# The setup of a fused attention and FFN kernel, reordered: input loaded first, weight transposes behind the first projections

## The chip, the cores and the metric

The kernel runs on one core of one Trainium2 chip. The metric is device time in microseconds (us). The kernel before takes 1523.02 us, the median of three runs (1521.12 to 1525.32).

## The reference

The input holds 8 sequences of 512 tokens and 128 channels, in float32. One layer is computed, with two attentions and a mixture of four experts:

```python
# first half: z = layernorm(x); 16 heads of 8 channels, no mask
x = x + _L0_attn_ref(_layernorm(x), ...)   # z + softmax(q k^T / SCALING) v @ w_proj + b_proj, q, k, v from norm(z) @ w_qkv
# second half: y = layernorm(x)
h = _rms(y, n1_w); q = _rms(heads(wq), qn_w); k = _rms(heads(wk), kn_w); v = heads(wv)
y = y + attention(q, k, v, causal) @ wo.T  # 32 of 128 channels of the update set to 0
xf = _rms(y, n2_w)
moe = sum of wts[:, e] * expert_e(xf)      # the top 2 of 4 experts by softmax(xf @ gate_w.T)
x = x + (y + moe)
```

The weights of the second half are used transposed (`@ wq.T` and so on), and they lie in memory the other way round.

## The kernel before

Each engine has its own program, written out by hand; the engines meet at semaphores. The work is cut into tasks (`("stats", 0)`, `("qk", 1)`, `("rows", 0, "q", 1)`, `("score", 0, 5)`), and `slots()` writes one list of tasks that all engines walk in the same order; each engine issues its part of a task and passes over tasks in which it has none. The second task field is the layer (0 is the first attention, 1 the causal one). The first slot of the list holds the preparation of sequence 0 and its first attention; the third slot is a loop of six passes in which the second half of one sequence runs beside the first half of the next.

What concerns this change happens before the first attention scores:

- SP issues all loads: the first attention's weights (`wqkv_raw`) and small vectors first, then 22 other weight loads, and the input `x` of sequence 0 last. All weight loads count on one semaphore, `w_loaded`, and 26 of them are awaited together (`W_LOADS`) by PE and ACT.
- POOL writes the identity and the masks, then zeroes the big operand buffers `q_tok[0]`, `k_t[0]`, `v_one[0]`, `q_tok[1]`, `k_t[1]`, `v_one[1]` and `k_tok` (L565 to L571). Only behind these does it take its part of the tasks.
- PE transposes the 31 blocks of 128 x 128 weights of the second half (L972) into the two PSUM buffers `wide`, eight at a time; ACT and DVE copy them to `wt` in turn (L634, L733). Then PE builds the router's weights and three small vectors in `turn` (L974, L975), which DVE copies.
- Then the tasks begin. `stats` 0 and 1: DVE takes means and variances of `x` and of `z` (L760, L763), POOL computes `rstd` (L577, L593), and `apply` on DVE normalises (L772). `norm_t` transposes the result on PE, `qk` and `v` are the projections (L1033, L1043), read by ACT (L655, L662). `part1`, `part2` and `parts_in_rows` split q and k into three bfloat16 parts that lie side by side in `q_tok` and `k_tok` (DVE, then ACT for q and POOL for k: L615 to L617). `rows` transposes them on PE (L1060), half the heads at a time, into `wide`; DVE copies q (L834), and DVE and ACT copy k (L836, L681). Then come the score tiles (L1076), each reduced by DVE to a row maximum (L846).

A `wide` buffer is filled again only when its readers have counted on `wide_free`. PE issues strictly in the order of its program, so a fill that waits holds up all that stands behind it.

The task list of the start, as it was:

```python
start = ([("stats", 0), ("apply", 0), ("stats", 1), ("apply", 1), ("norm_t", 0), ("qk", 0), ("v", 0), ("part1", 0),
          ("part2", 0), ("parts_in_rows", 0), ("res1",), ("rows", 0, "q", 0), ("rows", 0, "q", 1), ("rows", 0, "k", 0),
          ("rows", 0, "k", 1)] + tiles_of(0, 0, AHEAD) + [("max_rows", 0, 0)])
```

## Time and profile before

| | before |
|---|---|
| median of the runs | 1523.02 us |
| span of the profiled execution, first to last instruction | 1529.5 us |
| PE busy | 1221.3 us, 80% |
| DVE busy | 1005.2 us, 66% |
| ACT busy | 790.5 us, 52% |
| POOL busy | 189.4 us, 12% |
| first slice of 40 (38 us): PE, DVE, ACT, POOL | 1, 1, 1, 8 tenths busy |

The page of the profile gives the span of one execution, and no time beside it; the span is 6.5 us longer than the median of the runs. The slices of the page show the setup: in the first one only POOL is busy, in every later slice PE is at 5 tenths or more. One digit of PEclk stands for the granted TensorE clock in tenths of full speed.

### The profile page before, as it was taken

How to read it: one execution, taken by the hardware profiler on the slowest of the kernel's cores; microseconds unless marked ns; L12 is line 12 of the kernel's file. 1: busy time of each engine (PE TensorE's matmuls, PEld its weight loads, DVE VectorE, ACT ScalarE, POOL GpSimd, SP SyncE). 2: the span in 40 equal slices, each digit the busy share in tenths (PEclk: the TensorE clock that was granted, in tenths of full speed). 3: DMA queues.
4: the chain of work that ended last, by engine and by line, in shares of the span. 5: the costliest groups of instructions: out<-in, count | busy, mean ns of one | idle time of the engine just before them, and what ended most of it. 6: DMA issues, size and time to landing. Idle time of an engine off the chain costs nothing.

```text
span 1529.5 us, 24767 instructions
## 1 busy us (share of the span) xinstructions
PE 1221.3 (80%) x8370; PEld 612.5 (40%) x8370; DVE 1005.2 (66%) x2361; ACT 790.5 (52%) x916; POOL 189.4 (12%) x239
## 2 busy tenths in 40 slices
PE   1795689888787897878977887878978789878877
PEld 1333234433443434524444344434335244454544
DVE  1675878786487847786567865877467875754522
ACT  1274275546454683647545574546736476453252
POOL 8103001210030100210012100301002010110000
PEclk8599799989998999989999899989999899978688
DMA  2000000000000000000000000000000000000000
GB/s 67 8 1 8 0 1 1 9 0 1 9 1 8 1 1 9 8 1 1 1 9 8 1 1 9 8 1 1 1 9 1 1 1 1 8 1 1 7 1 7
DMA packets 12652, 8.19 MB, mean 5 GB/s; under 512 B 1129, under 2 KB 12526, under 8 KB 12526
## 3 DMA queue, kind: packets, MB, share of 16 engines
q1 hardware_dynamic: 12526, 6.50, 1.5%
q8 instruction: 81, 1.33, 0.4%
q14 instruction: 45, 0.37, 0.1%
HBM read 4.40 MB, written 2.10 MB: 4 GB/s over the span
## 4 chain that ended last, share of the span: by engine, by line
PE 41%; DVE 23%; issue 19%; ACT 8%; DVEq 6%; POOL 3%; POOLq 0%; DMA 0%; ACTq 0%
DVE neg_max L846 10%; PE score L1076 9%; PE pv L1118 7%; PE wide L1157 7%; DVEq L745 6%; PE wide L1103 5%; PE score L1169 4%; ACT probs L697 3%; PE turn L984 2%; ACT k_t L681 2%; PE wide L1060 1%; DVE x L947 1%; PE score L1079 1%; ACT room L719 1%; DVE bn L760 1%
## 5 line engine op out<-in xcount | busy, mean ns | idle before, releaser
L846 DVE TENSOR_REDUCE neg_max<-score 128x1 f32<-128x512 f32 (+3 forms) x1024 | 562.6, 586 | 239.4 <-PE score L1079 162.8
L697 ACT ACTIVATE probs<-wide 128x1024 f32<-128x1024 f32 (+3 forms) x512 | 430.9, 863 | 372.2 <-PE wide L1103 197.1
L1076 PE MATMUL score<-k_t,q_t 128*128 128x512 bf16 (+3 forms) x1024 | 369.1, 377 | 173.6 <-DVE neg_max L846 119.7
L1076 PEld LDWEIGHTS score<-k_t,q_t 128*128 128x128 bf16 x1024 | 100.8, 100 | 502.0 <-DVE neg_max L846 348.6
L1103 PE MATMUL wide<-q_t,k_t 128*128 128x512 bf16 (+3 forms) x1024 | 283.4, 349 | 15.4 <-ACT probs L697 6.4
L1118 PE MATMUL pv<-probs,v_one 128*32 128x512 f32 (+3 forms) x2048 | 241.8, 545 | 1.0 <-ACT probs L697 0.8
L1103 PEld LDWEIGHTS wide<-q_t,k_t 128*128 128x128 bf16 x1024 | 97.0, 100 | 97.4 <-ACT probs L697 29.1
L687 ACT ACTIVATE q_t<-turn 128x1024 bf16<-128x1024 bf16 x64 | 65.4, 1022 | 95.7 <-PE turn L1090 95.6
L1079 PE MATMUL score<-mask_qk,id_b 128*128 128x128 bf16 x512 | 113.1, 226 | 0.0
L1106 PE MATMUL wide<-mask_kq,id_b 128*128 128x128 bf16 x512 | 105.1, 226 | 0.0
L1157 PE MATMUL wide<-att_t,wt 128*128 128x512 f32 x144 | 76.0, 669 | 12.0 <-ACT k_t L681 6.8
L577 POOL TENSOR_TENSOR ms<-mv,eps 128x4 f32<-128x4 f32 x24 | 4.8, 199 | 634.2 <-DVE mv L763 634.2
L719 ACT ACTIVATE room<-wide 128x1024 f32<-128x1024 f32 x48 | 49.1, 1023 | 58.4 <-PE wide L1157 57.9
L947 DVE SCALAR_TENSOR_TENSOR x<-score,wts,x 128x96 f32<-128x96 f32 x128 | 40.7, 318 | 53.7 <-PE score L1169 45.2
L1118 PEld LDWEIGHTS pv<-probs,v_one 128*32 128x32 f32 x2048 | 41.3, 110 | 70.1 <-issue 62.1
L1169 PE MATMUL score<-wt,room 128*128 128x96 f32 x512 | 65.9, 290 | 3.4 <-ACT room L719 1.8
L1169 PEld LDWEIGHTS score<-wt,room 128*128 128x128 f32 x512 | 63.7, 205 | 6.7 <-DVE neg_max L846 3.6
L681 ACT ACTIVATE k_t<-wide 64x2048 bf16<-64x2048 bf16 x32 | 59.5, 1867 | 11.8 <-PE wide L1060 11.8
L615 POOL TENSOR_TENSOR k_tok<-rest,part 128x512 bf16<-128x512 f32 x16 | 18.4, 1152 | 379.5 <-DVE part L821 379.5
L1157 PE MATMUL wide<-room,wt 128*128 128x512 f32 x128 | 58.3, 598 | 5.8 <-ACT probs L697 3.8
L703 ACT ACTIVATE o_t<-pv 128x512 f32<-128x512 f32 x64 | 38.2, 597 | 42.3 <-PE pv L1118 42.1
L1079 PEld LDWEIGHTS score<-mask_qk,id_b 128*128 128x128 bf16 x512 | 51.6, 101 | 9.3 <-issue 5.6
(156 smaller groups left out, 1408.5 us busy)
## 6 DMA issues: line engine op xcount, KB each, us to landing
x<-in_L_attn_z_dram SPq DMA_DIRECT2D x8, 256.0 KB, 2.9
out_dram<-x SPq DMA_DIRECT2D x8, 256.0 KB, 2.3
room<-in_L_ffn_e_l_dram SPq DMA_DIRECT2D x2, 256.0 KB
room<-in_L_ffn_e_up_dram SPq DMA_DIRECT2D x2, 128.0 KB
room<-in_L_ffn_e_w_dram SPq DMA_DIRECT2D x2, 128.0 KB
room<-in_L_ffn_e_l_dram SPq DMA_DIRECT2D x2, 128.0 KB
room<-in_L_ffn_e_down_dram SPq DMA_DIRECT2D x2, 128.0 KB
room<-in_L_attn_w_qkv_dram SPq DMA_DIRECT2D x1, 192.0 KB
```

The source lines that it names most:

```text
L681: nc.scalar.activation(flat(k_t[layer][0:ROWS, 0, 4 * half:4 * half + 4, :]), flat(wide[buf][0:ROWS, :, :]).bitcast(BF16), ACT.Copy).then_ ...
L687: nc.scalar.activation(flat(q_t[layer][:, 2 * g:2 * g + 2, :]), turn[:, :].bitcast(BF16), ACT.Copy).then_inc(turn_free, 1)
L697: nc.scalar.activation(probs[:, i % RING, 2 * half:2 * half + 2, c0:], wide[buf][:, :, c0:], ACT.Exp).then_inc(wide_free[buf], 1)
L745: dve.drain()
L846: nc.vector.tensor_reduce(neg_max[:, layer, qb, h:h + 1], score[buf][:, 0:width], AX.X, ALU.max, negate=True).then_inc(score_free, 1)
L1076: ins = nc.tensor.matmul(score[buf][:, 0:width], q_t[layer][:, h // 2, P * qb:P * (qb + 1)], k_t[layer][:, h % 2, h // 2, 0:width], start= ...
L1079: ins = nc.tensor.matmul(score[buf][:, P * qb:width], id_b[:, :], mask_qk[:, :], start=False, stop=True)
L1103: ins = nc.tensor.matmul(wide[buf][:, k, c0:], k_t[layer][:, k, pair, P * kb:P * (kb + 1)], q_t[layer][:, pair, c0:], start=True, stop=not ...
L1106: ins = nc.tensor.matmul(wide[buf][:, k, c0:c0 + P], id_b[:, :], mask_kq[:, :], start=False, stop=True)
L1118: ins = nc.tensor.matmul(pv[32 * j:32 * j + 32, c0:], v_one[layer][:, kb, GROUP * g + j, :], probs[:, i % RING, j, c0:], start=(kb == 0), ...
L1157: ins = nc.tensor.matmul(wide[buf][:, a, :], wt[:, at + len(srcs) * a + k, :], moving, start=(k == 0), stop=(k == len(srcs) - 1))
L1169: ins = nc.tensor.matmul(score[buf][:, OUTC * e:OUTC * (e + 1)], hid[source][:, a, P * k:P * (k + 1)], wt[:, at + a, KEPT:], start=(a == 0 ...
```

## The change

Nothing is computed otherwise; work is moved.

- SP loads `x` first, then `wqkv_raw` and the two vectors of the first attention, on a semaphore of their own (`qkv_loaded`); the other 23 loads follow.
- The transposes of the 31 weight blocks become four tasks `weights` 0 to 3 (8, 8, 8 and 7 blocks), and the router's part a task `gate`. Tasks 0, 1 and `gate` stand behind `part2`, tasks 2 and 3 behind the last `rows`. All four are copied by ACT.
- `q_tok[0]` and `k_tok` are zeroed by DVE; `v_one[0]` by POOL before its tasks; `k_t[0]` by POOL behind the second `rstd`; `q_tok[1]`, `k_t[1]` and `v_one[1]` by POOL behind `res1`, which now stands behind `weights` 3.
- PE waits for two counts of `consts` before its first task, for a third before the first score, and for a fourth before the second attention's `qk`.

```diff
-SETUP_FILLS = {"wide": (NWT + 7) // 8, "score": 2, "turn": 1, "pv": 0, "step": 0}
+W_FILLS = (NWT + 7) // 8
+SETUP_FILLS = {"wide": 0, "score": 2, "turn": 0, "pv": 0, "step": 0}
 FILLS = {
-    "wide": ("qk", "v", "rows", "shifted", "expert"),
+    "wide": ("qk", "v", "rows", "shifted", "expert", "weights"),
     "score": ("score", "project", "down"),
-    "turn": ("norm_t", "max_rows", "group_out", "att_t", "router"),
+    "turn": ("norm_t", "max_rows", "group_out", "att_t", "router", "gate"),
     "pv": ("values",),
...
     start = ([("stats", 0), ("apply", 0), ("stats", 1), ("apply", 1), ("norm_t", 0), ("qk", 0), ("v", 0), ("part1", 0),
-              ("part2", 0), ("parts_in_rows", 0), ("res1",), ("rows", 0, "q", 0), ("rows", 0, "q", 1), ("rows", 0, "k", 0),
-              ("rows", 0, "k", 1)] + tiles_of(0, 0, AHEAD) + [("max_rows", 0, 0)])
+              ("part2", 0), ("weights", 0), ("weights", 1), ("gate",), ("parts_in_rows", 0), ("rows", 0, "q", 0),
+              ("rows", 0, "q", 1), ("rows", 0, "k", 0), ("rows", 0, "k", 1), ("weights", 2), ("weights", 3), ("res1",)]
+             + tiles_of(0, 0, AHEAD) + [("max_rows", 0, 0)])
     out, before, done = [], SETUP_FILLS, {}
...
         w_loaded = sem("w_loaded")
+        qkv_loaded = sem("qkv_loaded")
         x_loaded = sem("x_loaded")
...
         consts = sem("consts")
-        w_ready = sem("w_ready")
+        qkv_ready = sem("qkv_ready")
+        bias_ready = sem("bias_ready")
...
-            load(wqkv_raw, t["L0_attn_w_qkv"])
+            src = t["L0_attn_z"].rearrange("b (t p) d -> b p t d", p=P)
+            dst = out.rearrange("b (t p) d -> b p t d", p=P)
+            sp.dma_start(x[:, :, :], src[0]).then_inc(x_loaded, 16)
+            sp.dma_start(wqkv_raw, t["L0_attn_w_qkv"]).then_inc(qkv_loaded, 16)
             for i, name in enumerate(("ln_scale", "ln_bias")):
-                load(cols[:, i:i + 1], t[f"L0_attn_{name}"].rearrange("(p a) -> p a", a=1))
+                sp.dma_start(cols[:, i:i + 1], t[f"L0_attn_{name}"].rearrange("(p a) -> p a", a=1)).then_inc(qkv_loaded, 16)
             for i, name in enumerate(("n1_w", "n2_w")):
...
                 load(stage[:, at:at + 2, :].rearrange("p k c -> p (k c)"), t[f"L0_ffn_{name}"])
-            src = t["L0_attn_z"].rearrange("b (t p) d -> b p t d", p=P)
-            dst = out.rearrange("b (t p) d -> b p t d", p=P)
-            sp.dma_start(x[:, :, :], src[0]).then_inc(x_loaded, 16)
             for s in range(SEQS):
...
             nc.gpsimd.tensor_copy(mask_kq[:, :], mask_f[:, 1, :]).then_inc(consts, 1)
-            for i in range(2):
-                nc.gpsimd.memset(q_tok[i][:, :, :, :], 0.0)
-                nc.gpsimd.memset(k_t[i][:, :, :, :], 0.0)
-                nc.gpsimd.memset(v_one[i][:, :, :, :], 0.0)
-            link(nc.gpsimd.memset(k_tok[:, :, :, :], 0.0))
-            for i in range(2):
-                nc.gpsimd.memset(v_one[i][:, :, :, HD:HD + 1], 1.0)
-            nc.gpsimd.memset(k_tok[:, :, :, MAX_ROW:MAX_ROW + 2], 1.0).then_inc(consts, 1)
             nc.gpsimd.memset(credit[:, 1:2], 0.0).then_inc(out_stored, 16)
-            pool.wait_ge(w_ready, 3)
+            link(nc.gpsimd.memset(v_one[0][:, :, :, :], 0.0))
+            nc.gpsimd.memset(v_one[0][:, :, :, HD:HD + 1], 1.0).then_inc(consts, 1)
...
                     nc.gpsimd.tensor_tensor(rstd[w][:, :], ms[w][:, :], eps[:, 2, :], ALU.pow).then_inc(rstd_ready[w], 1)
+                    if w == 1 and now.first_seq():
+                        nc.gpsimd.memset(k_t[0][:, :, :, :], 0.0).then_inc(consts, 1)
                 elif name == "res1":
...
                     pool.wait_ge(n_ready[0], now.seq(1, 1))
+                    if now.first_seq():
+                        pool.wait_ge(bias_ready, 1)
                     add(res1[:, :, :], x[:, :, :], z[:, :, :])
...
                     add(res1[:, :, :], res1[:, :, :], b_proj[:, :].unsqueeze(1).broadcast_to([P, BLOCKS, D])).then_inc(res1_ready, 1)
+                    if now.first_seq():
+                        nc.gpsimd.memset(q_tok[1][:, :, :, :], 0.0)
+                        nc.gpsimd.memset(k_t[1][:, :, :, :], 0.0)
+                        link(nc.gpsimd.memset(v_one[1][:, :, :, :], 0.0))
+                        nc.gpsimd.memset(v_one[1][:, :, :, HD:HD + 1], 1.0).then_inc(consts, 1)
                 elif name == "keep_y":
...
         def _(act):
-            act.wait_ge(w_loaded, 16 * W_LOADS)
+            act.wait_ge(qkv_loaded, 16 * QKV_LOADS)
             raw = wqkv_raw.rearrange("p (n j) -> p j n", j=3)
             nc.scalar.activation(wqkv1[:, 0, :], raw[:, 0, :], ACT.Copy, scale=SCALE)
-            nc.scalar.activation(wqkv1[:, 1:3, :], raw[:, 1:3, :], ACT.Copy).then_inc(w_ready, 1)
-            for u in range(0, W_SETUP, 2):
-                act.wait_ge(wide_full, u + 1)
-                nc.scalar.activation(wt[:, 8 * u:8 * u + 8, :].rearrange("p (a c) n -> p a (c n)", a=2),
-                                     wide[0][:, :, :], ACT.Copy).then_inc(wide_free[0], 1)
+            nc.scalar.activation(wqkv1[:, 1:3, :], raw[:, 1:3, :], ACT.Copy).then_inc(qkv_ready, 1)
...
                     nc.scalar.activation(v_one[layer][:, :, :, 0:HD], wide[buf][:, 0, :].rearrange("p (t h d) -> p t h d", h=HEADS, d=HD),
+                                         ACT.Copy).then_inc(wide_free[buf], 1)
+                elif name == "weights":
+                    u = args[0]
+                    buf, full, _, _ = wide_of(now)
+                    n = min(8, NWT - 8 * u)
+                    act.wait_ge(wide_full, full)
+                    nc.scalar.activation(flat(wt[:, 8 * u:8 * u + n, :]), flat(wide[buf][:, :, :])[:, 0:n * P],
                                          ACT.Copy).then_inc(wide_free[buf], 1)
...
             nc.vector.memset(credit[:, 2:3], 0.0).then_inc(score_full, 2)
-            for u in range(1, W_SETUP, 2):
-                dve.wait_ge(wide_full, u + 1)
-                m = min(8, NWT - 8 * u)
-                nc.vector.tensor_copy(wt[:, 8 * u:8 * u + m, :].rearrange("p a n -> p (a n)"),
-                                      wide[1][:, :, :].rearrange("p a n -> p (a n)")[:, 0:m * P]).then_inc(wide_free[1], 1)
-            dve.wait_ge(turn_full, 1)
-            nc.vector.tensor_copy(gate_t[:, :], turn[:, 0:EXPERTS])
-            nc.vector.tensor_copy(b_proj[:, :], turn[:, 128:256]).then_inc(w_ready, 1)
-            rows = turn[:, 256:256 + 2 * HD].rearrange("p (a d) -> p a d", a=2)
-            nc.vector.tensor_copy(qk_w[:, 1, :], rows[:, 1, :])
-            nc.vector.tensor_scalar(qk_w[:, 0, :], rows[:, 0, :], SCALE, None, ALU.mult).then_inc(turn_free, 1)
-            nc.vector.memset(lgc[:, :, :], 0.0).then_inc(w_ready, 1)
+            nc.vector.memset(q_tok[0][:, :, :, :], 0.0)
+            nc.vector.memset(k_tok[:, :, :, :], 0.0)
+            nc.vector.memset(lgc[:, :, :], 0.0)
...
                         ins.then_inc({1: n_ready[0], 2: y_ready, 3: n_ready[1], 4: n_ready[2]}[w], 1)
+                elif name == "gate":
+                    dve.wait_ge(turn_full, turn_of(now)[0])
+                    nc.vector.tensor_copy(gate_t[:, :], turn[:, 0:EXPERTS])
+                    nc.vector.tensor_copy(b_proj[:, :], turn[:, 128:256]).then_inc(bias_ready, 1)
+                    rows = turn[:, 256:256 + 2 * HD].rearrange("p (a d) -> p a d", a=2)
+                    nc.vector.tensor_copy(qk_w[:, 1, :], rows[:, 1, :])
+                    nc.vector.tensor_scalar(qk_w[:, 0, :], rows[:, 0, :], SCALE, None, ALU.mult).then_inc(turn_free, 1)
+                    nc.vector.memset(k_tok[:, :, :, MAX_ROW:MAX_ROW + 2], 1.0)
                 elif name == "head_rms":
...
-            pe.wait_ge(w_loaded, 16 * W_LOADS)
-            pe.wait_ge(consts, 1)
-            for u in range(W_SETUP):
-                if u >= 2:
-                    pe.wait_ge(wide_free[u % 2], u // 2)
-                for k in range(8 * u, min(8 * u + 8, NWT)):
-                    ins = nc.tensor.transpose(wide[u % 2][:, k % 8 // 4, k % 4 * P:k % 4 * P + P], stage[:, k, :], id_f[:, :])
-                ins.then_inc(wide_full, 1)
-            nc.tensor.transpose(turn[:, 0:EXPERTS], gate_raw[:, :], id_f[0:EXPERTS, 0:EXPERTS])
-            nc.tensor.matmul(turn[:, 128:128 + D + 2 * HD], ones_row[:, :], row[:, :], start=True, stop=True).then_inc(turn_full, 1)
-            pe.wait_ge(w_ready, 3)
             pe.wait_ge(consts, 2)
...
                     turn_read(now, ("norm_t", layer))
+                    if now.first_seq():
+                        pe.wait_ge(consts, 4) if layer else pe.wait_ge(qkv_ready, 1)
+                        if layer:
+                            written(now, *(("weights", u) for u in range(W_FILLS)))
+                            turn_read(now, ("gate",))
                     buf = wide_wait(now)
...
                     ins.then_inc(wide_full, 1)
+                elif name == "weights":
+                    u = args[0]
+                    if u == 0:
+                        pe.wait_ge(w_loaded, 16 * W_LOADS)
+                    buf = wide_wait(now)
+                    for k in range(8 * u, min(8 * u + 8, NWT)):
+                        ins = nc.tensor.transpose(wide[buf][:, k % 8 // 4, k % 4 * P:k % 4 * P + P], stage[:, k, :], id_f[:, :])
+                    ins.then_inc(wide_full, 1)
+                elif name == "gate":
+                    pe.wait_ge(turn_free, turn_of(now)[1])
+                    nc.tensor.transpose(turn[:, 0:EXPERTS], gate_raw[:, :], id_f[0:EXPERTS, 0:EXPERTS])
+                    nc.tensor.matmul(turn[:, 128:128 + D + 2 * HD], ones_row[:, :], row[:, :], start=True, stop=True).then_inc(turn_full, 1)
                 elif name == "rows":
...
+                        if now.first_seq() and not layer:
+                            pe.wait_ge(consts, 3)
                         written(now, ("rows", layer, "k", 1), ("rows", layer, "q", 1))
```

PE's program up to the first maxima; `wide<-id_f,room` are the weight transposes, `turn<-room` the gate. Before:

```order
L972 MATMUL wide<-id_f,room 128x128 x31
L974 MATMUL turn<-id_f,room 128x4
L975 MATMUL turn<-room 128x144
L984 MATMUL turn<-id_f,n 128x128 x4
L1033 MATMUL wide<-wqkv,n_t 128x256 x4
L1043 MATMUL wide<-wqkv,n_t 128x128 x4
L1060 MATMUL wide<-id_b,q_tok 128x128 x32
L1060 MATMUL wide<-id_b,k_tok 128x128 x32
L1076 MATMUL score<-k_t,q_t 128x512 x22
```

And PE's program now:

```order
L962 MATMUL turn<-id_f,n 128x128 x4
L1017 MATMUL wide<-wqkv,n_t 128x256 x4
L1027 MATMUL wide<-wqkv,n_t 128x128 x4
L1037 MATMUL wide<-id_f,room 128x128 x16
L1042 MATMUL turn<-id_f,room 128x4
L1043 MATMUL turn<-room 128x144
L1058 MATMUL wide<-id_b,q_tok 128x128 x32
L1058 MATMUL wide<-id_b,k_tok 128x128 x32
L1037 MATMUL wide<-id_f,room 128x128 x15
L1076 MATMUL score<-k_t,q_t 128x512 x22
```

Sixteen transposes have moved between the projections and the q rows, and fifteen stand directly ahead of the first score.

POOL's program from the masks to the first task work of the second sequence. Before:

```order
L563 CAST mask_kq<-room 128x128
L565 MEMSET q_tok 128x4096
L566 MEMSET k_t 128x8192
L567 MEMSET v_one 128x2048
L565 MEMSET q_tok 128x4096
L566 MEMSET k_t 128x8192
L567 MEMSET v_one 128x2048
L568 MEMSET k_tok 128x4096
L570 MEMSET v_one 128x64
```

And POOL's program now, from the same place:

```order
L546 CAST mask_kq<-room 128x128
L547 MEMSET credit 128x1
L548 MEMSET v_one 128x2048
L549 MEMSET v_one 128x64
L552 TENSOR_TENSOR ms<-mv,eps 128x4
L568 TENSOR_TENSOR rstd<-ms,eps 128x4
L552 TENSOR_TENSOR ms<-mv,eps 128x4
L568 TENSOR_TENSOR rstd<-ms,eps 128x4
L570 MEMSET k_t 128x8192
L600 TENSOR_TENSOR k_tok<-rest,part 128x64x8
L601 COPY k_tok<-part 128x64x3x8
```

One of seven big memsets is left ahead of POOL's first `rstd`, and the zeroing of `k_t[0]` now stands directly behind the second one.

## Rows read from the trace of the kernel before

**Rows 1.** Waits before 60 us: engine, line waited for: us in total, times, longest.

```profile
DVE z L772 <- POOL rstd L593: 8.8, 1, 8.8
```

**Rows 2.** Timeline, POOL before 32 us: start, us, engine, line, operation.

```profile
3.71 3.52 POOL L565 MEMSET q_tok<- 128x4096 bf16 x1
...
7.16 6.93 POOL L566 MEMSET k_t<- 128x8192 bf16 x1
14.03 1.81 POOL L567 MEMSET v_one<- 128x2048 f32 x1
...
31.84 0.20 POOL L577 TENSOR_TENSOR ms<-mv,eps 128x4 f32<-128x4 f32 x1
```

**Rows 3.** Timeline of the setup on DVE, PE and ACT.

```profile
0.92 0.06 DVE L729 MEMSET credit<- 128x1 f32 x1
...
15.56 4.51 PE L972 MATMUL wide<-id_f,room 128*128 128x128 f32 x24 [15.56 <-DMA room<-in_L_ffn_e_out_dram]
...
20.11 1.02 ACT L634 ACTIVATE wt<-wide 128x1024 f32<-128x1024 f32 x1 [1.52 <-PE wide L972]
20.52 0.98 PE L972 MATMUL wide<-id_f,room 128*128 128x128 f32 x7 [0.45 <-DVE wt L733]
...
23.16 0.87 DVE L760 BATCH_NORM_STATS2 bn<-x 128x6 f32<-128x128 f32 x4
24.10 0.38 DVE L763 BATCH_NORM_AGGREGATE mv<-bn 128x2 f32<-128x6 f32 x4
```

**Rows 4.** Groups by line and shape before 60 us, DVE's memsets: busy, mean ns.

```profile
L824 DVE MEMSET q_tok<- 128x64 uint32 x1 | 0.1, 112 | 0.0
...
L741 DVE MEMSET lgc<- 128x16 f32 x1 | 0.1, 72 | 0.0
```

**Rows 5.** DMA issues before 60 us, the input: count, KB, us to landing.

```profile
x<-in_L_attn_z_dram SPq DMA_DIRECT2D x2, 256.0 KB, 3.3
```

**Rows 6.** Timeline from the second variance to the first score.

```profile
36.17 1.01 POOL L593 TENSOR_TENSOR rstd<-ms,eps 128x4 f32<-128x4 f32 x1
...
46.08 0.60 ACT L662 ACTIVATE v_one<-wide 128x512 f32<-128x512 f32 x1 [0.69 <-PE wide L1043]
...
48.24 1.06 ACT L672 ACTIVATE q_tok<-part 128x1024 bf16<-128x1024 bf16 x1 [1.56 <-DVE part L821]
...
50.82 3.59 PE L1060 MATMUL wide<-id_b,q_tok 128*128 128x128 bf16 x32 [4.77 <-ACT q_tok L674]
...
53.67 1.27 POOL L577 TENSOR_TENSOR res<-res,b_proj 128x512 f32<-128x512 f32 x1
...
54.20 3.09 PE L1060 MATMUL wide<-id_b,k_tok 128*128 128x128 bf16 x32
...
56.16 3.63 ACT L681 ACTIVATE k_t<-wide 64x2048 bf16<-64x2048 bf16 x2 [5.39 <-PE wide L1060]
...
59.89 0.52 PE L1076 MATMUL score<-k_t,q_t 128*128 128x512 bf16 x1 [2.60 <-issue]
```

**Rows 7.** Three lines of DVE's TENSOR_SCALAR: ns min/median/max, first and last start.

```profile
L775 DVE TENSOR_SCALAR n<-y_new,rstd x32: 273/1058/1481, 141.7 to 1335.9; 128x128 f32<-128x128 f32 x32
...
L772 DVE TENSOR_SCALAR n<-z,mv,rstd x32: 336/341/347, 37.2 to 1150.3; 128x128 f32<-128x128 f32 x32
...
L789 DVE TENSOR_SCALAR hsum<-hsum x8: 226/226/228, 160.4 to 1349.1; 128x128 f32<-128x128 f32 x8
```

**Rows 8.** Timeline, POOL and DVE from 141.59 us.

```profile
141.59 1.15 POOL L615 TENSOR_TENSOR k_tok<-rest,part 128x512 bf16<-128x512 f32 x1
141.66 4.78 DVE L775 TENSOR_SCALAR n<-y_new,rstd 128x128 f32<-128x128 f32 x4 [1.24 <-POOL rstd L593]
```

**Rows 9.** Windows view, one stretch: us, busy PE, PEld, DVE, ACT, POOL; PEclk; DMA.

```profile
52.00:56.00 4.00, 4.00 (x40) 4.00 (x39) 2.45 (x2) 0.00 (x0) 2.79 (x3) 0.50 0.00 0
```

**Rows 10.** Timeline, PE on the k rows of the second sequence.

```profile
147.72 2.18 PE L1060 MATMUL wide<-id_b,k_tok 128*128 128x128 bf16 x32 [0.57 <-DVE q_t L834]
```

**Rows 11.** Span and mean granted clock.

```profile
core 0: 1529.5 us, clock 0.915
```

More of the change, by code:

```diff
@@ L285, in slots @@
         for task in order:
-            done[task] = done.get(task, 0) + times
+            done[task] = done.get(task, 0) + times * (SEQS if task[0] in ("weights", "gate") else 1)
         out.append(slot)
@@ L479, in flat @@
             return a.rearrange("p a n -> p (a n)")
-        W_LOADS = 26
-        W_SETUP = SETUP_FILLS["wide"]
+        QKV_LOADS = 3
+        W_LOADS = 26 - QKV_LOADS
         block = ctx.enter_context(nc.Block())
```

## The prediction

> **What bounds the kernel now.** I read the slices of the page first: in the first 38 us only POOL is busy, and from then on the pattern of PE, DVE and ACT repeats. The change touches only what comes before the first score, so the question is which wait ends last there. The waits view before 60 us has DVE waiting 8.8 us for the first `rstd` [rows 1]. DVE had its statistics of `x` ready at 24.10 + 0.38 = 24.5 us [rows 3], but POOL starts on them only at 31.84: it is zeroing buffers without a pause from 3.71 on, two of them for 6.93 us each [rows 2]. The weight transposes, which wait for the last load until 15.56 us and end at 21.5 [rows 3], are hidden behind POOL and bound nothing.
>
> From 31.84 everything is one chain: `rstd`, `apply`, `stats`, the second `rstd` at 36.17, transposes and projections until 46.05, the split parts, the q and k rows, and the first score at 59.89 [rows 6]. That is 28.05 us, and what is put into this chain counts in full. Behind the first score the order of all engines is as before, so I take a shift of the first score as a shift of the end.
>
> **The change part by part.**
>
> *POOL starts earlier.* In the changed program POOL reaches its first `rstd` after 3.71 us of preamble, one `v_one` of 1.81 us [rows 2], and half a us for a small memset and two short waits: about 6.0 us. DVE must be ready too. It starts at 0.98 [rows 3] and now zeroes two buffers, as 2048 words of four bytes each. The trace has no large memset on DVE. Its small ones take 112 ns for 64 words and 72 ns for 16, so 0.83 ns a word [rows 4], which gives 1.76 us for each large one. The bounds: at the least nothing; at the most the 3.52 us that POOL takes for the same buffer [rows 2]. I take 1.76. DVE is free at 0.98 + 3.5 + 0.1 = 4.6 us. The input, now the first load, lands 3.3 us after its issue when the queue is empty [rows 5], so at about 4.1. Statistics take 24.48 - 23.16 = 1.32 us [rows 3]: ready at 5.9, and POOL starts at 6.1 instead of 31.84. Term: **-25.7 us** (bounds -25.8, and -22.3 where a memset takes 3.52).
>
> The Trainium skill says, in "VectorE: DVE Perf Modes", section "Zero memsets can be issued as uint32 (trn2)", that a memset takes one cycle an element and that zeroes over 2-byte elements can be issued four bytes at a time. At the 0.96 GHz of that page this is 2.1 us a buffer; the term would be -25.0.
>
> *The zeroing of `k_t[0]` collides with `apply` 1.* It stands directly behind the second `rstd` on POOL, at 6.1 + 36.17 + 1.01 - 31.84 = 11.45 us, and lasts 6.93 us. At the same moment DVE starts the four TENSOR_SCALAR of `apply` 1. By its program POOL has no one waiting for this memset for a long time, so at first sight it is free. But the trace has one place of the same build: at 141.59 POOL goes from a `rstd` straight into L615 and further operations, and DVE's four TENSOR_SCALAR of L775, released by that `rstd`, take 4.78 us [rows 8], although one of them takes 273 ns at best (median 1058, [rows 7]). They end one by one with POOL's operations. So DVE can be locked out by POOL for a whole operation. Is L772 such an operation? It never meets a busy POOL in this trace. Its 341 ns are 68 more than the 273 of L775, and L775's are 47 more than the 226 of L789, over the same 128 elements [rows 7]. L789 has constants for scalars, L775 one scalar read per partition, L772 two. A step of 50 to 70 ns for each scalar read explains all three with one kind of operation; that L772 runs at half rate and reads its second scalar free would explain it too, but less simply. I take it that L772 is locked out: the first of the four ends with the memset at 18.4, three more follow at 0.28 us, so `apply` 1 ends at 19.35 instead of 12.65. Term: **+6.7 us** (bounds 0 and +6.9).
>
> This collision is also what the Trainium skill gives, in "SBUF — State Buffer", section "Who interferes with whom": a VectorE tensor_scalar in a mode that uses two ports and a GpSimd instruction exclude each other, and the second to issue waits until the first has finished. The trace agrees for L775. The rule names no exception for a GpSimd memset, which only writes; no row here shows one beside such an operation.
>
> *`weights` 0 and 1 ahead of the q rows.* PE waits for all 23 loads there. They land at 15.56 in the trace before [rows 3], and PE comes to the place at about 46.05 - 25.7 + 6.7 = 27 us: 11 us of cover, and us for us a loss without it. PE itself is idle from 46.05 to 50.82 [rows 6] and hides the transposes. ACT is not idle enough: after `v` (ends 46.68) it had 1.56 us until `parts_in_rows` at 48.24 [rows 6]. Now the first eight transposes take some 1.4 us (24 took 4.51 [rows 3]), then two copies of 1.02 [rows 3], the second behind its own transposes: 46.05 + 1.4 + 2.05 + 0.1 = 49.6. The q rows start **+1.4 us** later (bounds 0, +2.0). The gate's copies on DVE lie between `part2` and the q rows, where DVE waits; before, they fitted between the last transposes (21.5) and the statistics at 23.16 [rows 3], so without that cover they cost 1.6 us at most.
>
> *`weights` 2 and 3 ahead of the first score.* The eight of task 2 run while ACT copies the second half of k, which ends at 59.79 [rows 6]. Task 3 needs the very buffer that this copy frees, and the first score stands behind it on PE. Seven transposes took 0.98 us [rows 3], a little more at the lower clock: **+1.2 us** (bounds 1.0, 2.5). ACT's two copies then fall into time when it waits for the first maxima.
>
> *PE's clock.* In 52 to 56 us, the rows of q and k, the granted clock is 0.50, that is 1.2 GHz [rows 9], after PE had nothing to do. Sixteen k transposes there held ACT's copy back for 56.16 - 54.20 = 1.96 us [rows 6]. In the second sequence, at 147.72, all 32 take 2.18 us instead of 3.09 [rows 6, 10]. The moved transposes now keep PE busy shortly before. Half a batch of q and half a batch of k are on the path: up to -1.8, nothing if the clock falls anyway. I take **-1.0 us**.
>
> *POOL's second batch* behind `res1` is 3.52 + 6.93 + 1.81 + 0.2 = 12.5 us. On the old time axis `res1` ends at 54.94 [rows 6], so the batch ends near 67.5. DVE's copies and maxima there read PSUM, and L772 is not among them; its first cast from SBUF follows the sixteenth maximum, and sixteen scores of 0.52 us from 59.89 on [rows 6] end after 68.2 at the earliest. Cost nothing; without that margin up to 6.9 us.
>
> Sum: -25.7 + 6.7 + 1.4 + 1.2 - 1.0 = -17.4 us. Against the profiled span of 1529.5 that is 1512.1; the runs lie 6.5 below the span, so against their median of 1523.0 it is **1505.6 us**.
>
> **The rivals.**
>
> 1. *No collision.* L772 runs in a mode that needs no port of POOL, or a memset does not exclude it. For it: half rate with a second scalar read free gives the 341 ns as well. Then the term +6.7 falls away: -24.1, **1498.9 us**.
> 2. *The input or `consts` comes late.* If the first load lands with all the others, at 15.6, POOL starts at 17.0 instead of 6.1, and of the gain 10.9 us are lost: -6.5, **1516.5 us**. Against it: 3.3 us from issue to landing [rows 5], and DMA queues that have nothing else in them yet.
> 3. *Slower: the clock of the loop.* PE's mean granted clock is 0.915 [rows 11], so (1 - 0.915) / 0.5 = 17% of the span, 260 us, is at the lower level. If the shifted start leads the six passes into longer low stretches, each us there costs up to half a us where PE binds. To eat 17.4 us and more it must add 35 us of low clock, and 50 us to reach **1531 us**; from 17% to 19% the gain is gone. Nothing in the order of the loop has changed, so I see no cause.
>
> **How the numbers follow.** The forecast gets 0.58, rival 1 gets 0.34, rival 2 gets 0.05, rival 3 gets 0.03. The time is the forecast's, 1505.6 us, its own range 1502 to 1509. With rival 1 in it (1498.9, less up to 2 for the clock) and the upper bounds of the memsets and of the ACT term, the range is 1496.5 to 1509.5. A measurement of this kernel can tell a change of about 0.3%, 4.6 us. Forecast and rival 1 are far beyond, rival 2 by 1.9 us, part of it within: faster 0.95, the same 0.03, slower 0.02.
>
> **What would show each step.** POOL's first `ms` at 6 us, and DVE's two memsets of 1.8 us each, or the first term is wrong. The four L752 of `n` (L772 now) taking 7.8 us together, with the first one near 6.9, or rival 1 holds and they take 1.1. ACT's `parts_in_rows` about 3 us behind the end of its copy of `v`, and seven transposes between ACT's last `k_t` and the first score. The first score at 42.5 us with the collision, 35.8 without. The distance from the first score to the end should be the same as before within 3 us; if it is not, the shift was not carried through, and the reason lies in the loop.

## The result and the profile after

The changed kernel takes 1508.62 us (median of 4 runs, 1500.37 to 1509.5), the kernel before 1524.17 us beside it (4 runs, 1521.12 to 1531.24). The ratio is 0.9885, with a 95% interval of 0.9851 to 0.992. The forecast was 1505.6 us, with a range of 1496.5 to 1509.5, and 0.95 on faster. The whole interval of the ratio lies below 1, so the kernel is faster, by a little over 1%.

The span of the profiled execution fell from 1529.5 us [rows 11] to this, with the mean granted clock behind it:

```profile
core 0: 1507.8 us, clock 0.925
```

The first score moved from 59.89 [rows 6] to 40.87 us, that is by 19.0, and the stretch behind it from 1469.6 to 1466.9. The timeline of the changed kernel up to the first score (start, us, engine, line, operation, in brackets the idle time before it and what ended it):

```profile
1.37 1.76 DVE L719 MEMSET q_tok<- 128x2048 uint32 x1 [0.39 <-issue]
...
3.51 1.76 DVE L720 MEMSET k_tok<- 128x2048 uint32 x1 [0.38 <-issue]
...
3.76 1.81 POOL L548 MEMSET v_one<- 128x2048 f32 x1
...
5.37 0.87 DVE L740 BATCH_NORM_STATS2 bn<-x 128x6 f32<-128x128 f32 x4
...
6.79 0.20 POOL L552 TENSOR_TENSOR ms<-mv,eps 128x4 f32<-128x4 f32 x1 [0.94 <-DVE mv L743]
...
12.09 6.93 POOL L570 MEMSET k_t<- 128x8192 bf16 x1
12.17 7.49 DVE L752 TENSOR_SCALAR n<-z,mv,rstd 128x128 f32<-128x128 f32 x4 [1.47 <-POOL rstd L568]
...
19.77 1.09 PE L962 MATMUL turn<-id_f,n 128*128 128x128 f32 x4 [19.77 <-DVE n L752]
...
28.38 0.69 DVE L810 CAST part<-rest 128x1024 bf16<-128x1024 f32 x1
...
29.34 1.06 ACT L661 ACTIVATE q_tok<-part 128x1024 bf16<-128x1024 bf16 x1
...
31.91 3.42 PE L1058 MATMUL wide<-id_b,q_tok 128*128 128x128 bf16 x32 [3.06 <-ACT q_tok L663]
...
36.30 3.63 ACT L670 ACTIVATE k_t<-wide 64x2048 bf16<-64x2048 bf16 x2 [4.44 <-PE wide L1058]
...
40.08 0.96 PE L1037 MATMUL wide<-id_f,room 128*128 128x128 f32 x7 [0.70 <-ACT k_t L670]
...
40.87 0.59 PE L1076 MATMUL score<-k_t,q_t 128*128 128x512 bf16 x2
```

Read it against rows 2, 3 and 6. POOL's first `ms` starts at 6.79 instead of 31.84. The zeroing of `k_t[0]` (L570) and DVE's second normalisation (L752) start within 0.08 us of each other, and PE gets its operand only at 19.77. From there the chain is the old one, with two batches of weight transposes in it.

The L752 of `n` in the view of that line, those of all sequences together (ns min/median/max, first and last start), beside the same instruction for `z`:

```profile
L752 DVE TENSOR_SCALAR z<-x,mv,rstd x32: 336/342/347, 8.2 to 1125.8; 128x128 f32<-128x128 f32 x32
L752 DVE TENSOR_SCALAR n<-z,mv,rstd x32: 328/341/6918, 12.2 to 1131.8; 128x128 f32<-128x128 f32 x32
```

The longest of 32 lasts 6918 ns where the median is 341. Before, all 32 had lain within 336 to 347 ns [rows 7]. The same view of 12 to 20 us has the four of the first sequence alone:

```profile
L752 DVE TENSOR_SCALAR n<-z,mv,rstd x4: 328/3528/6918, 12.2 to 19.3; 128x128 f32<-128x128 f32 x4
```

A median of 3528 between a least of 328 and a longest of 6918 says that two of the four are long and two short: DVE takes in the second while the first is still held, and both rows last nearly as long as the memset. Two narrow windows of the timeline show how they go through:

```profile
12.17 6.99 DVE L752 TENSOR_SCALAR n<-z,mv,rstd 128x128 f32<-128x128 f32 x2 [1.47 <-POOL rstd L568]
...
19.08 0.58 DVE L752 TENSOR_SCALAR n<-z,mv,rstd 128x128 f32<-128x128 f32 x2
```

The memset ends at 19.02. The first two end within 0.14 us behind that, far less than 341 ns each, as if most of their work had been done by then; what exactly was held back no row shows. The other two then run normally. The waits view of the first 45 us (total, times, longest) shows what this does to the engines around it: DVE's 8.8 us for the first `rstd` [rows 1] are 1.5, and PE now has its longest wait on the held instruction.

```profile
PE turn L962 <- DVE n L752: 19.8, 1, 19.8
...
DVE z L752 <- POOL rstd L568: 1.5, 1, 1.5
```

From the second part's cast on DVE (end of L810, 29.07) to the start of the q rows it took 2.62 us before and takes 2.84 now. The chain in segments:

| from, to | before | after | difference |
|---|---|---|---|
| start, POOL's first `ms` | 31.84 | 6.79 | -25.05 |
| `ms`, `apply` 1 on DVE | 5.38 | 5.38 | 0 |
| `apply` 1, first `norm_t` on PE | 1.38 | 7.60 | +6.22 |
| `norm_t`, end of `part2` | 9.60 | 9.30 | -0.30 |
| `part2`, q rows | 2.62 | 2.84 | +0.22 |
| q rows, ACT's `k_t` copy | 5.34 | 4.39 | -0.95 |
| `k_t` copy, first score | 3.73 | 4.57 | +0.84 |
| sum | 59.89 | 40.87 | -19.02 |

### The profile page after: what moved, and what is told of

It reads as the page before. It is cut to its first block, busy times and chain, and to the rows that moved or that the text cites. A ratio compares the mean times of both kernels' runs of the same rounds, so it can differ in the third digit from the quotient of the medians.

```text
span 1507.8 us, 24770 instructions
## 1 busy us (share of the span) xinstructions
PE 1213.1 (80%) x8370; PEld 609.2 (40%) x8370; DVE 1012.1 (67%) x2362; ACT 792.9 (53%) x918; POOL 183.0 (12%) x236
## 4 chain that ended last, share of the span: by engine, by line
PE 41%; DVE 24%; issue 18%; ACT 7%; DVEq 6%; POOL 2%; POOLq 0%; DMA 0%; ACTq 0%
DVE neg_max L835 10%; PE score L1076 9%; PE pv L1118 7%; PE wide L1157 7%; DVEq L725 6%; PE wide L1103 6%; PE score L1169 4%; ACT probs L686 2%; PE turn L962 2%; ACT k_t L670 2%; DVE x L936 1%; DVE n L755 1%; PE wide L1017 1%; PE score L1079 1%; PE wide L1058 1%
## 5 line engine op out<-in xcount | busy, mean ns | idle before, releaser
L708 ACT ACTIVATE room<-wide 128x1024 f32<-128x1024 f32 x48 | 49.2, 1024 | 56.2 <-PE wide L1157 55.8
```

## The experiments

My theory was that a GpSimd memset and a VectorE tensor_scalar of this build exclude each other, so that the held instruction costs 6.3 us of the chain. The rivals were that something else delays that instruction, or that the hold is there but is hidden by a later wait. Each kernel starts from the changed one. "First score" is read from its profiled execution; times are single ones unless a median is given. Where a row of the first score says `x1`, the record of its first matmul is missing: two weight loads stand ahead of it, and DVE's first maximum starts 0.20 us behind it instead of 0.41. The time is then that of the second matmul, 0.2 us late, or 0.4 at the lower clock.

### Let DVE finish first

```diff
                     if w == 1 and now.first_seq():
+                        pool.wait_ge(n_ready[0], 1)
                         nc.gpsimd.memset(k_t[0][:, :, :, :], 0.0).then_inc(consts, 1)
```

> POOL waits for the end of apply 1 on DVE before it zeroes k_t[0]; all else as in the changed kernel. Theory A (a running POOL memset locks this TENSOR_SCALAR of DVE out): the four TENSOR_SCALAR of n take 1.1 us together instead of 7.49, apply 1 ends at 13.3 instead of 19.66, the memset runs from 13.3 to 20.2 and is over before the k parts (near 22.8), so the first score comes at 34.5 instead of 40.87 (one us either way for PE's clock), and the whole time falls by about 6 us to some 1502. Rival (DVE waited for something else that comes at that time, such as the result of rstd): the four still end near 19.6 and the first score stays at 40.9.

```profile
12.16 1.11 DVE L753 TENSOR_SCALAR n<-z,mv,rstd 128x128 f32<-128x128 f32 x4 [1.47 <-POOL rstd L568]
...
13.34 6.92 POOL L571 MEMSET k_t<- 128x8192 bf16 x1 [1.21 <-DVE n L753]
...
23.06 1.15 POOL L601 TENSOR_TENSOR k_tok<-rest,part 128x512 bf16<-128x512 f32 x1 [2.79 <-DVE part L811]
...
35.09 0.38 PE L1077 MATMUL score<-k_t,q_t 128*128 128x512 bf16 x1
```

The timeline shows four instructions in 1.11 us, the memset behind them, POOL's k parts still released by DVE and not by the memset, and the first score at 35.09 instead of 40.87. DVE's first maximum starts at 35.29 instead of 41.28, 6.0 us earlier. The collision is the cause, and nearly all of it reached the first score. The median is 1498.72 us (1496.18 to 1502.51, ratio to before 0.9822, 0.9795 to 0.9849). The intervals of this ratio and of the changed kernel's lie directly next to each other, so I ran both again:

> e1 once more, beside e10 on the same chip, to see whether its ratio of 0.9822 repeats. First score 35.1; median 1496 to 1502. If e10 is really 1.0 us ahead at the first score, that is 0.07% and cannot be told from this one by the medians.

First score 34.65, median 1502.81 us (1495.31 to 1505.98), ratio 0.9848 (0.9814 to 0.9882).

> The changed kernel once more, beside e5 on the same chip, to see what it is worth over more runs. The first score must again come at 40.9 us within half a us. If the scatter of the whole time comes from PE's granted clock behind the first score, the span behind the first score goes with the mean clock, at about 6 to 7 us for each 0.01 (1469.6 us at 0.915, 1466.9 at 0.925, 1456.5 to 1463.6 at 0.929 to 0.935 so far), and the median lies between 1503 and 1509.

First score 41.02, median 1502.04 us (1498.14 to 1507.25), ratio 0.9858 (0.9825 to 0.989). The first score repeats to 0.15 us; the whole time doesn't. The 6 us are certain at the first score, and not shown by the medians. The parts of the chain don't repeat as well as their sum does:

```profile
32.67 1.96 PE L1058 MATMUL wide<-id_b,q_tok 128*128 128x128 bf16 x32 [3.06 <-ACT q_tok L663]
...
36.23 3.63 ACT L670 ACTIVATE k_t<-wide 64x2048 bf16<-64x2048 bf16 x2 [3.62 <-PE wide L1058]
```

The same 32 q rows behind the same 3.06 us of idle time took 3.42 us in the first profile and 1.96 here, and ACT's `k_t` copy starts 3.56 us behind their start instead of 4.39. In return the q rows began 3.32 us behind `part2` instead of 2.84.

### What is held, and how the hold is passed on

One memset as eight of 1024 elements, back to back:

```diff
-                        nc.gpsimd.memset(k_t[0][:, :, :, :], 0.0).then_inc(consts, 1)
+                        for piece in range(8):
+                            ins = nc.gpsimd.memset(flat(k_t[0][:, piece // 4, :, :])[:, 1024 * (piece % 4):1024 * (piece % 4 + 1)], 0.0)
+                        ins.then_inc(consts, 1)
```

> The memset of k_t[0] is cut into eight memsets of 1024 elements, in the same place. Theory A with a lock per operation and turns taken: each of the four TENSOR_SCALAR waits for one piece of about 0.87 us, apply 1 takes about 3.6 us and ends near 15.8, first score near 37. Rival A2 (POOL keeps the lock while it has work queued): 7.5 us, first score 40.9. Rival A3 (DVE, once in, keeps its turn): about 1.9 us, first score near 35.3.

```profile
12.09 7.21 POOL L571 MEMSET k_t<- 128x1024 bf16 x8
12.17 7.77 DVE L754 TENSOR_SCALAR n<-z,mv,rstd 128x128 f32<-128x128 f32 x4 [1.47 <-POOL rstd L568]
```

```profile
L754 DVE TENSOR_SCALAR n<-z,mv,rstd x4: 327/3667/7195, 12.2 to 19.6; 128x128 f32<-128x128 f32 x4
```

The timeline and the view of the line: smaller pieces didn't help. The first instruction lasts 7195 ns, through all eight memsets of 952 to 957 ns each, which take 7.21 us together since each overlaps the next by some 0.06 us; the median shows again that two of the four were held. Then with `pool.drain()` between the pieces:

```diff
+                            if piece < 7:
+                                pool.drain()
```

> The eight memsets of 1024 elements again, now with a drain of POOL between them. In e2 the pieces overlapped each other by 0.06 us and the first two TENSOR_SCALAR were held until all eight were done (7.77 us together). If the lock passes to DVE whenever POOL has nothing in its pipe, the four TENSOR_SCALAR wait for one piece of 0.95 us each and take about 3.9 us, apply 1 ends near 16.1, first score near 37.3. If POOL keeps the lock while its queue holds work, 7.8 us and 41.7 as in e2.

Windows of its timeline:

```profile
12.16 1.01 DVE L756 TENSOR_SCALAR n<-z,mv,rstd 128x128 f32<-128x128 f32 x2 [1.47 <-POOL rstd L568]
...
13.09 1.15 DVE L756 TENSOR_SCALAR n<-z,mv,rstd 128x128 f32<-128x128 f32 x2
...
13.14 0.95 POOL L571 MEMSET k_t<- 128x1024 bf16 x1
```

The first two end at 13.17, behind the first piece (12.07 to 13.02). The second piece starts at 13.14, and the other two end at 14.24, just behind it. The third's row starts at 13.09, ahead of the second piece, and it is held all the same, so the start of a row isn't yet the moment at which DVE gets through. The hold is passed on where POOL pauses, and POOL takes it again in its turn: 2.08 us for the four instead of 7.49, and the first score at 35.93. The expected 3.9 us had one instruction go through at each gap; it was two. That POOL keeps the hold from one memset to the next without a gap is shown by this pair.

The third of this kind changes DVE's instruction and leaves the memset whole:

```diff
-                        if w < 3:
+                        if w == 1 and now.first_seq():
+                            ins = nc.vector.scalar_tensor_tensor(out=dst[:, k, :], in0=src[:, k, :], scalar=mv[w][:, k, 0:1],
+                                                                 in1=rstd[w][:, k:k + 1].broadcast_to([P, D]),
+                                                                 op0=ALU.subtract, op1=ALU.mult)
+                        elif w < 3:
```

> The four operations of n in apply 1 of the first sequence are SCALAR_TENSOR_TENSOR (the mean as scalar, rstd broadcast as a second input) instead of TENSOR_SCALAR with two scalars; the whole memset of k_t[0] stays beside them. Theory A (the lock bears on the kind of DVE operation, one that streams one SBUF input through two ports): the new form is not held by a memset that reads nothing, the four take 1.3 to 1.6 us, first score near 35. Rival (anything DVE does with SBUF waits while POOL writes, or DVE waits for the result of rstd): the first of the four again lasts 6.9 us and the first score stays at 40.9.

```profile
12.07 6.92 POOL L570 MEMSET k_t<- 128x8192 bf16 x1
12.16 1.14 DVE L752 SCALAR_TENSOR_TENSOR n<-z,mv,rstd 128x128 f32<-128x128 f32 x4 [1.47 <-POOL rstd L568]
```

```profile
L752 DVE SCALAR_TENSOR_TENSOR n<-z,mv,rstd x4: 346/348/353, 12.2 to 13.0; 128x128 f32<-128x128 f32 x4
```

The same arithmetic with a second input from SBUF runs beside the memset in 1.14 us, and the first score is at 35.13. So it isn't SBUF, the data or POOL as such; it is the kind of DVE instruction. The kernel before agrees: DVE's statistics of `x` at 23.16 [rows 3] read SBUF beside a memset of POOL that ran from 19.23 to 26.16, and took the same 0.87 us as without one. The Trainium skill, in "SBUF — State Buffer", section "Who interferes with whom", has both halves: tensor_scalar can enter a mode that takes the pair of ports shared with GpSimd, and an instruction with two SBUF inputs contends only with a GpSimd instruction that reads SBUF. These runs agree with both, at 6918 ns and at 348; which mode an instruction ran in, no trace shows.

### Which part brings what

The input as the last load again:

```diff
-            sp.dma_start(x[:, :, :], src[0]).then_inc(x_loaded, 16)
             sp.dma_start(wqkv_raw, t["L0_attn_w_qkv"]).then_inc(qkv_loaded, 16)
...
+            sp.dma_start(x[:, :, :], src[0]).then_inc(x_loaded, 16)
             for s in range(SEQS):
```

> The input is again the last load, all else as in the changed kernel. If the input's place in the queue matters: it lands near 16 us, POOL starts on the first rstd near 17.5 instead of 6.79, and with the collision kept the first score comes near 51.6, 10.7 later. If DVE's memsets or POOL set the start anyway, or the input lands early even so, the first score moves by less than 3 us.

```profile
16.37 0.88 DVE L740 BATCH_NORM_STATS2 bn<-x 128x6 f32<-128x128 f32 x4 [11.06 <-DMA x<-in_L_attn_z_dram]
...
23.16 7.49 DVE L752 TENSOR_SCALAR n<-z,mv,rstd 128x128 f32<-128x128 f32 x4 [1.47 <-POOL rstd L568]
...
41.18 1.06 ACT L661 ACTIVATE q_tok<-part 128x1024 bf16<-128x1024 bf16 x1
...
43.76 1.96 PE L1058 MATMUL wide<-id_b,q_tok 128*128 128x128 bf16 x32 [3.06 <-ACT q_tok L663]
...
52.10 0.38 PE L1076 MATMUL score<-k_t,q_t 128*128 128x512 bf16 x1
```

DVE waits 11.06 us for `x`, and the first score is at 52.10, 11.2 later (11.0 by DVE's first maximum); 1510.29 us. Of the 19.0 us, 11 hang on the order of the loads. The run also shows the moved transposes at the lower clock: ACT starts on the parts at 41.18, though `part2` ended at 40.37.

All transposes ahead of `norm_t`, with and without the collision:

```diff
-    start = ([("stats", 0), ("apply", 0), ("stats", 1), ("apply", 1), ("norm_t", 0), ("qk", 0), ("v", 0), ("part1", 0),
-              ("part2", 0), ("weights", 0), ("weights", 1), ("gate",), ("parts_in_rows", 0), ("rows", 0, "q", 0),
-              ("rows", 0, "q", 1), ("rows", 0, "k", 0), ("rows", 0, "k", 1), ("weights", 2), ("weights", 3), ("res1",)]
+    start = ([("stats", 0), ("apply", 0), ("stats", 1), ("apply", 1), ("weights", 0), ("weights", 1), ("weights", 2),
+              ("weights", 3), ("gate",), ("norm_t", 0), ("qk", 0), ("v", 0), ("part1", 0),
+              ("part2", 0), ("parts_in_rows", 0), ("rows", 0, "q", 0),
+              ("rows", 0, "q", 1), ("rows", 0, "k", 0), ("rows", 0, "k", 1), ("res1",)]
```

> The four weight tasks and the gate stand ahead of norm_t 0 again (ACT still copies all of them), all else as in the changed kernel, the collision too. If moving the weights behind the projections carried the gain, the first score comes 5 us or more later than 40.87. I expect the locked apply 1 (end at 19.66) to cover most of it: the transposes run from 15.6, ACT's copies end near 21 and the gate's near 21.6, so norm_t starts at 21.6 instead of 19.77; the chain behind it is 1.1 shorter and warmer: first score 39.5 to 41.5, that is no difference to speak of.

```profile
16.17 5.93 PE L1038 MATMUL wide<-id_f,room 128*128 128x128 f32 x31 [16.17 <-DMA room<-in_L_ffn_e_out_dram]
...
21.38 1.83 ACT L652 ACTIVATE wt<-wide 128x1024 f32<-128x1024 f32 x2 [0.50 <-PE wide L1038]
...
22.65 0.16 DVE L762 COPY gate_t<-turn 128x4 f32<-128x4 f32 x1 [3.00 <-PE turn L1044]
...
23.30 0.63 PE L963 MATMUL turn<-id_f,n 128*128 128x128 f32 x4 [0.69 <-DVE qk_w L766]
```

The expectation was 39.5 to 41.5 and the first score came at 42.71: the gate's copies on DVE end after 22.65, and `norm_t` starts at 23.30 instead of 19.77. Later transposes win 1.7 to 1.8 us here, or 1.5 us when the missing record is allowed for in each. The kernel took 1499.4 us, one execution.

> POOL waits for apply 1 before it zeroes k_t[0] (no collision), and the weight tasks and the gate stand ahead of norm_t 0 as in e7. With the collision, e7's first score came at 42.71 against 40.87 and 41.02: moving the weights was worth 1.7 us. Theory: with apply 1 over at 13.3 the transposes still begin when the weights land, near 16, and norm_t still waits for the gate near 23.3, so the first score stays at 42.7, and moving the weights is then worth 42.7 - 35.1 = 7.6 us. Rival (the lock, not the weights, held e7 back): first score near 37.

```profile
12.16 1.12 DVE L754 TENSOR_SCALAR n<-z,mv,rstd 128x128 f32<-128x128 f32 x4 [1.47 <-POOL rstd L569]
...
23.34 0.63 PE L964 MATMUL turn<-id_f,n 128*128 128x128 f32 x4 [0.69 <-DVE qk_w L767]
...
42.26 1.01 PE L1078 MATMUL score<-k_t,q_t 128*128 128x512 bf16 x2 [2.88 <-ACT k_t L672]
```

With the wait for `n_ready` as well, the first score is at 42.26, against 35.09 and 34.65 with the transposes behind: 7.2 to 7.6 us. The transposes can't start before the last load, at 16.17 and 16.41 in these two profiles. Moving the weights is worth little as long as the collision hides that load, and much without it. The kernel took 1508.53 us.

### All stalls taken out

Two more edits on top of the wait, the second on top of the first. First, DVE zeroes `q_tok[0]` and `k_tok` behind `apply` 1 instead of at its start:

```diff
+                    if w == 1 and now.first_seq():
+                        ins.then_inc(n_ready[0], 1)
+                        nc.vector.memset(q_tok[0][:, :, :, :], 0.0)
+                        nc.vector.memset(k_tok[:, :, :, :], 0.0)
```

> Two edits on the changed kernel: the wait of POOL for apply 1, and DVE's two large memsets behind apply 1; the weight tasks stay where the change put them. POOL starts at 5.74 as in e5, apply 1 ends at 12.25, and with the clock of e1 the first score comes at 34.0 (e1 35.09, e5 33.59). Time behind the first score as ever, 1455 to 1470 us by PE's clock; the median 1495 to 1501.

First score 33.44, median 1502.4 us (1490.53 to 1505.19), ratio 0.9834 (0.9795 to 0.9872). Then the weight transposes in the second slot, behind sequence 1's `part2` (the gate stays, and waits for its loads itself; the four tasks are gone from the first slot):

```diff
+    second = first_half(False, True, True)
+    at = second.index(("part2", 0)) + 1
+    second[at:at] = [("weights", u) for u in range(W_FILLS)]
```

> Three edits on the changed kernel: POOL waits for the end of apply 1 before it zeroes k_t[0]; DVE zeroes q_tok[0] and k_tok behind apply 1 instead of ahead of the first statistics; all four weight tasks stand in the second sequence's preparation, between part2 and parts_in_rows, where PE sat idle for 8.45 us before. Expected: POOL starts on the first rstd at 5.9 (6.78 with the wait alone), apply 1 ends at 12.4, no copy of weights before the first score. If PE's clock does not need those transposes, first score near 32.8; if it stays low on the rows without them, near 34.5. The whole time: 1496 to 1499, hardly to be told from the kernel with the wait alone (1498.7).

```profile
3.86 0.87 DVE L742 BATCH_NORM_STATS2 bn<-x 128x6 f32<-128x128 f32 x4 [2.85 <-DMA x<-in_L_attn_z_dram]
...
5.74 0.20 POOL L555 TENSOR_TENSOR ms<-mv,eps 128x4 f32<-128x4 f32 x1
...
12.62 1.76 DVE L760 MEMSET q_tok<- 128x2048 uint32 x1 [0.37 <-issue]
...
24.56 3.60 PE L1065 MATMUL wide<-id_b,q_tok 128*128 128x128 bf16 x32 [4.76 <-ACT q_tok L667]
```

`x` is there by 3.86, POOL starts at 5.74, and the first score is at 33.59. In the second sequence the transposes fall into a stretch in which PE had waited for ACT:

```profile
107.08 1.94 PE L1043 MATMUL wide<-id_f,room 128*128 128x128 f32 x16 [0.31 <-ACT qk L640]
...
109.26 1.90 PE L1043 MATMUL wide<-id_f,room 128*128 128x128 f32 x15 [0.24 <-ACT wt L655]
...
114.84 3.26 PE L1065 MATMUL wide<-id_b,q_tok 128*128 128x128 bf16 x32 [3.67 <-ACT q_tok L667]
```

The q rows still wait for ACT's `q_tok` for 3.67 us behind them, so nothing is late for them on PE. At the first score, however, nothing was won by it: 33.59 (some 33.4 with its missing record) against 33.44. The two ends of the chain show why. Without the fifteen transposes the first score follows the `k_t` copy sooner, after 4.10 us (3.9 with its missing record) instead of 4.58. But with PE idle for 4.76 us ahead of the q rows instead of 3.10, that copy itself starts 4.93 us behind the start of the q rows (24.56 to 29.49), and in the kernel with the transposes in place 4.38 (24.48 to 28.86): the 32 k rows took 2.67 us there and 2.10 here. The median is 1501.67 us (1490.37 to 1508.19), ratio 0.9851 (0.9814 to 0.9888). The 1488.6 us of its profiled span are one execution.

No version is shown to beat the changed kernel by its median. Its own two medians, 1508.62 and 1502.04, lie 6.6 us apart, as much as the 5.8 to 7.4 us that these kernels win at the first score; and the last kernel and the changed one, measured beside each other on one chip, have 1501.67 and 1502.04. The means lean the right way: 0.984 of the kernel before for the 24 executions without the collision, 0.987 for the ten with it, a difference of some 4 us. The expected medians were missed four times, by 0.8 to 2.7 us: 1502.04, 1502.81, 1502.4 and 1501.67 against 1503 to 1509, 1496 to 1502, 1495 to 1501 and 1496 to 1499.

## Why the prediction was right

The mechanism and the chain were right, and the size at the first score within 1.6 us. That the first median lies 3.0 us from the forecast is in part luck, since the second one of the same kernel is 6.6 us lower; both are within the range. The terms, in the order of the prediction, each measured in the first profile:

- **POOL starts earlier**: predicted -25.7, measured -25.05. A memset of DVE took 1.76 us as extrapolated from two small ones, but each had 0.38 or 0.39 us of "issue" ahead of it, which the sum lacked. From the start of one to the start of the next it is 2.14 us (1.37 to 3.51), so the second estimate that the prediction gives, 2.1 us a buffer and a term of -25.0, was the better one. The input wasn't on the path, since it was there by 3.86 (shown by the kernel whose DVE has no memsets first).
- **The collision**: predicted +6.7 with the first instruction near 6.9 and four in 7.8; measured +6.22, 6918 ns and 7.49. Here the forecast stood against rival 1, and three experiments decide for it. The mechanism was read from one place with other POOL instructions [rows 8]. Smaller than predicted, because two instructions and not one are held, and both finish within 0.14 us of the memset's end. (By the prediction's own parts `apply` 1 would end at 11.45 + 6.93 + 3 x 0.28 = 19.22, not 19.35; it ended at 19.66.)
- **`weights` 0 and 1**: predicted +1.4, measured +0.22. In this profile the term was mis-sized. Its copies on ACT do end 3.3 us behind the projections of `v`, but `v` itself took 1.05 us instead of 1.92, at a granted clock of 1.00 where it had been 0.50 before, while DVE's three steps to `part2` kept their 2.8 us. That is not a property of the kernel: in its second profile `v` took 1.91 us and the q rows came 0.70 us later than before, and with `x` last ACT started on the parts 0.8 us late.
- **`weights` 2 and 3**: predicted +1.2, measured +0.84, by seven transposes of 0.96 us between ACT's copy and the score.
- **PE's clock**: predicted -1.0, measured -0.95 in the q and k rows and -0.30 ahead of them. In the second profile it was -1.78 in the rows, the prediction's own bound, and nothing ahead of them. That the moved transposes are the cause is shown by all thirteen profiles together: from the start of the q rows to the `k_t` copy it takes 4.93 to 5.34 us in the four in which PE idled for 4.76 to 5.59 us ahead of them (the kernel before and the three without transposes in that place), and 3.56 to 4.51 in the nine with the transposes, in which it idled for 3.06 or 3.10.
- **POOL's second batch**: cost nothing. It ran from 35.75 to 48.1, and DVE's first cast from SBUF follows at 51.84.
- **No loss in the loop** (rival 3): the stretch behind the first score changed by -2.7 us, within the 3 that were allowed, but in the second profile it was 1459.1 us, 10.5 less than before. So the test of 3 us passed by luck: the stretch scatters more than that in unchanged code. Nothing was lost in the loop; that the shift was carried through to the end exactly, the totals can't show. Rival 2 falls with the input at 3.86.

The sum -17.4 met -19.0 at the first score; the second profile gives -18.9. Two things that the prediction said of the measurement were wrong. It took "the runs lie 6.5 below the span" for a property of the kernel. An execution's time is 1.7 us above its span (1509.5 for the 1507.8 above, 1531.24 for the 1529.5 of before); the profiled execution of before was simply the slowest of its four. This did no harm, because the sum was applied to the median. And it said that a measurement can tell a change of 4.6 us, while two medians of the changed kernel differ by 6.6. The right statement is that the change takes 19 us out of the start, and that the median fell by 15.6 us in one measurement and by 23.7 us in the other.

## What to carry to other kernels

Before a setup step is moved beside another engine's work, look through the whole trace for a place where that pair of instructions already meets: a line with a wide spread between its minimum and its median can tell of a hold that its new neighbour will meet too. A memset "for which nobody waits" is free only when its engine neither delays nor holds what runs beside it; a wait put ahead of it can make the chain shorter. What moving one part is worth depends on what else covers it: the weight transposes were worth 1.5 to 1.8 us with the collision in place and 7.2 to 7.6 without it. The parts of a chain can differ between two profiles of one kernel by more than their sum does, here by 0.8 against 0.15 us, so one profile alone doesn't show that a term was right or wrong.

## What the hardware showed

- Eight memsets without a gap held DVE's tensor_scalar for 7.2 us, as one of 6.93 did. With a drain between them two instructions got through behind each of the first two memsets, 2.08 us for all four. Where POOL's operations were tensor_tensor and copies back to back, DVE's four took 4.78 us and went through one by one [rows 8]. Why these let turns be taken and memsets don't is open; it was not tried.
- A memset on DVE beside one on POOL (at 12.62, above) kept its 1.76 us.
- The time of this kernel goes with PE's mean granted clock. Over the 33 runs of the kernel before that stand beside the experiments it was 1516 to 1534 us at 0.911 to 0.927 (correlation -0.75, about 8 us for each 0.01); the changed kernel had 1500.37 at 0.932 and 1509.5 at 0.925. Part of the higher clock of the changed kernel is its start, but in the record alone: before, the stretch from 25.9 to 46.3 us is shown at half clock, which is 20.4 x 0.5 / 1529 = 0.007 of the mean, and the start of the changed kernel is shown at 1.00. Yet its first four transposes took 1.09 us there and 1.08 before, against 0.63 where PE had run the weight transposes just ahead. So the clock shown behind a long idle time need not be the one at which PE worked; in the second profile `v` took 1.91 us with 1.00 shown. The rest of the difference is scatter whose cause no run here shows, and it hides differences of 6 us between medians.
